# A four-layer graph network: maximum and row work moved in the attention preludes, the untaken general paths rewritten as loops, and the last scale and shift loaded one stage earlier

## The edit

1. In the preludes of `gat8` and `gat3`, each tile has one reduction with absolute values instead of a maximum and a minimum; the reduction behind them is one instead of three operations; the comparisons that form the flag are two operations instead of four (in all three preludes).
2. The low part of `b.row` is computed between two tiles, not at the end of the prelude.
3. `gamma` and `beta` are loaded with the other weights of the last GAT, during the MLP of L2.
4. The general paths, which don't run on these inputs: VectorE's program of `gat_rowwise` loops over the 11 row tiles, which were unrolled (ScalarE's 11 tiles stay unrolled), and the two-sided network gets a function of its own, `gated_steps_general`, with loops over tiles and steps on every engine. `deg` becomes 1408 columns wide, and GpSimd fills its last 54.

```diff
+            def row_low():
+                dve.wait_ge(hi_ok, 1)
+                dve.tensor_tensor(b.row[32:32 + H, :], rowf[:, :], b.row[0:H, :].bitcast(F32),
+                                  ALU.subtract).then_inc(row_ok, 1)
...
             def peak(t):
                 dve.wait_ge(val_ok, t + 1)
-                for n, op in enumerate((ALU.max, ALU.min)):
-                    dve.tensor_reduce(peaks[:, n, t:t + 1], vals[:, t, :, 0:O], axis=AX.XY, op=op).then_inc(peak_ok, 1)
+                dve.tensor_reduce(peaks[:, t:t + 1], vals[:, t, :, 0:O], axis=AX.XY, op=ALU.max,
+                                  apply_absolute_value=True).then_inc(peak_ok, 1)
...
                     if t >= 2:
                         low(t - 2)
+                    if t == 5:
+                        row_low()
...
             else:
                 for t in range(early - 1, NT):
                     peak(t)
-                dve.wait_ge(peak_ok, 2 * NT)
-                c_.done(dve.tensor_reduce(absmax[:, 0:1], peaks[:, 0, :], axis=AX.X, op=ALU.max))
-                c_.step(dve.tensor_reduce(absmax[:, 1:2], peaks[:, 1, :], axis=AX.X, op=ALU.min))
-                dve.scalar_tensor_tensor(out=absmax[:, 0:1], in0=absmax[:, 1:2], scalar=-1.0, in1=absmax[:, 0:1],
-                                         op0=ALU.mult, op1=ALU.max).then_inc(max_ok, 1)
+                    if t == early + 2:
+                        row_low()
+                dve.wait_ge(peak_ok, NT)
+                dve.tensor_reduce(absmax[:, 0:1], peaks[:, :], axis=AX.X, op=ALU.max).then_inc(max_ok, 1)
...
-            c_.done(dve.tensor_scalar(whmax[:, 1:2], whmax[:, 0:1], WH_LOW if H > 1 else ONE_LOW, None, ALU.is_ge))
-            c_.step(dve.tensor_scalar(whmax[:, 2:3], whmax[:, 0:1], WH_HIGH if H > 1 else ONE_HIGH, None, ALU.is_le))
-            c_.step(dve.tensor_tensor(whmax[:, 1:2], whmax[:, 1:2], whmax[:, 2:3], ALU.mult))
-            c_.step(dve.tensor_tensor(g.near[:, :], ok[0:1, 0:1], whmax[:, 1:2], ALU.mult))
-            dve.wait_ge(hi_ok, 1)
-            c_.step(dve.tensor_tensor(b.row[32:32 + H, :], rowf[:, :], b.row[0:H, :].bitcast(F32), ALU.subtract))
+            c_.step(dve.scalar_tensor_tensor(out=whmax[:, 1:2], in0=whmax[:, 0:1], scalar=WH_LOW if H > 1 else ONE_LOW,
+                                             in1=ok[0:1, 0:1], op0=ALU.is_ge, op1=ALU.mult))
+            c_.step(dve.scalar_tensor_tensor(out=g.near[:, :], in0=whmax[:, 0:1], scalar=WH_HIGH if H > 1 else ONE_HIGH,
+                                             in1=whmax[:, 1:2], op0=ALU.is_le, op1=ALU.mult))
+            dve.wait_ge(row_ok, 1)
...
# gat_rowwise, VectorE
-                for r in range(NT):
-                    base = first + S * (NT * h + r)
+                with dve.Fori(0, NT) as r:
+                    base = h * (S * NT) + r * S + first
...
# gated_network
-        gated_steps(nc, g, tag, sides, gw, bias, scale, deg, nm)
+        if sides == 1:
+            gated_steps(nc, g, tag, sides, gw, bias, scale, deg, nm)
+        else:
+            gated_steps_general(nc, g, tag, gw, bias, scale, deg, nm)
...
# gated_steps_general, TensorE
+            with pe.Fori(0, STEPS) as step:
+                with pe.Fori(0, NT) as t:
+                    pe.wait_ge(copied, step * NT + t + 1)
+                    for f in range(2):
+                        mm = pe.transpose(turned[:, f * 128:(f + 1) * 128], tile[:, f, :], g.ident[:, :])
+                    mm.then_inc(turn_mm, 1)
+                hold(pe, turn_lo, step * NT + NT + 1, passed)
+                with pe.Fori(0, NT) as c:
+                    for m in range(M):
+                        sum_tile(m, 0, c, True, False)
+                        with pe.Fori(1, NT - 1) as t:
+                            sum_tile(m, t, c, False, False)
+                        mm = sum_tile(m, NT - 1, c, False, True)
+                    mm.then_inc(sums_mm, 1)
...
# batchnorm_out
-            sp.dma_start(gb[0:2, :], gamma_dram.rearrange("(k p) -> k p", p=128)).then_inc(w_in, 16)
-            sp.dma_start(gb[2:4, :], beta_dram.rearrange("(k p) -> k p", p=128)).then_inc(w_in, 16)
...
-            pe.wait_ge(w_in, 32)
             pe.transpose(back[1][:, 0, 0:4], gb[:, :], g.ident[0:4, 0:4]).then_inc(gb_mm, 1)
...
# program
+        gb = s.sb("gb", [4, 128], F32)
+        loads3 += [(gb[2 * i:2 * i + 2, :], d[name].rearrange("(k p) -> k p", p=128))
+                   for i, name in enumerate(("L3_gamma", "L3_beta"))]
         mlp_norm(nc, g, "mlp2", weights2, ACT.Tanh, loads3)
```

More of the change, by code:

```diff
@@ L875, in gat_prelude @@
         whmax = s.sb("whmax", [1, 3], F32)
-        peaks = s.sb("peaks", [128, 2, NT], F32)
+        peaks = s.sb("peaks", [128, NT], F32)
         absmax = s.sb("absmax", [128, 2], F32)
@@ L885, in gat_prelude @@
         cleared, rows_ok, peak_ok, max_ok, max_mm = (s.sem(k) for k in ("cleared", "rows_ok", "peak_ok", "max_ok", "max_mm"))
-        vhi_ok, vlo_ok, vsq_ok = (s.sem(k) for k in ("vhi_ok", "vlo_ok", "vsq_ok"))
+        vhi_ok, vlo_ok, vsq_ok, row_ok = (s.sem(k) for k in ("vhi_ok", "vlo_ok", "vsq_ok", "row_ok"))
         block = s.block()
@@ L1729, in _ @@
                     dve.tensor_copy(drow[:, a:a + wd], bank[2 + c][:, 0:wd]).then_inc(d_ok, 1)
-                dve.wait_ge(d_ok, 3 * h + 3)
-                for r in range(NT):
-                    base = first + S * (NT * h + r)
-                    dve.wait_ge(a_ok, NT * h + r + 1)
-                    dve.tensor_scalar(e[:, 0:N], drow[:, 0:N], b.sd[:, r, bass.ds(h, 1)], None, ALU.add).then_inc(v, 1)
-                    dve.tensor_scalar(bias[:, 0:N], g.A[:, r, 0:N], -1.0, -NEG, ALU.add, ALU.mult).then_inc(v, 1)
+                hold(dve, d_ok, 3 * h + 3, passed)
+                with dve.Fori(0, NT) as r:
+                    base = h * (S * NT) + r * S + first
+                    dve.wait_ge(a_ok, h * NT + r + 1)
+                    dve.tensor_scalar(e[:, 0:N], drow[:, 0:N], b.sd[:, bass.ds(r, 1), bass.ds(h, 1)].rearrange("p r h -> p (r h)"), None, ALU.add).then_inc(v, 1)
+                    dve.tensor_scalar(bias[:, 0:N], g.A[:, bass.ds(r, 1), 0:N].rearrange("p r i -> p (r i)"), -1.0, -NEG, ALU.add, ALU.mult).then_inc(v, 1)
                     dve.wait_ge(v, base + 2)
@@ L1745, in _ @@
                     dve.tensor_scalar(neg[:, :], neg[:, :], -1.0, None, ALU.mult).then_inc(sc_ok, 1)
-                    dve.wait_ge(p_ok, NT * h + r + 1)
+                    dve.wait_ge(p_ok, h * NT + r + 1)
                     dve.reciprocal(inv[:, :], total[:, :]).then_inc(v, 1)
@@ L1749, in _ @@
                     dve.tensor_scalar(p[:, 0:N], p[:, 0:N], inv[:, 0:1], None, ALU.mult).then_inc(pn_ok, 1)
-                    dve.wait_ge(t_mm, NT * h + r + 1)
+                    dve.wait_ge(t_mm, h * NT + r + 1)
                     for q in range(3):
@@ L2022, in gated_network @@
         scale = s.sb("scale", [128, 3], F32)
-        deg = s.sb("deg", [128, sides, N], F16)
+        deg = s.sb("deg", [128, sides, NP], F16)
         nm = [s.sb(f"nm{i}", [128, NT, D], F16) for i in range(2)]
@@ L2063, in _ @@
             pool.memset(one16[:, :], 1.0).then_inc(one_ok, 1)
+            pool.memset(deg[:, :, N:NP], 0.0).then_inc(one_ok, 1)
             if sides == 1:
@@ L2487, in _, with gated_steps_general, cols, tile_of @@
             each_step(dve, whole)
-def batchnorm_out(nc, g, raw, H, O, gamma_dram, beta_dram, out_dram):
+def gated_steps_general(nc, g, tag, gw, bias, scale, deg, nm):
+    M, W, STEPS = 4, 128, 5
+    with ExitStack() as ctx:
+        s = Scope(nc, ctx, "step" + tag)
+        uv = [s.sb(f"uv{p}", [128, M, W], F16) for p in range(2)]
+        st = [s.sb(f"st{p}", [128, 2, W], F16) for p in range(2)]
+        rs = [s.sb(f"rs{p}", [128, 2, W], F16) for p in range(2)]
+        rsf, r, z = (s.sb(k, [128, 2, W], F32) for k in ("rsf", "r", "z"))
+        tile = s.sb("tile", [128, 2, W], F32)
+        turned = s.ps("turned", [128, 2 * W], F32)
+        sums = s.ps("sums", [128, M, W], F32)
+        rz = s.ps("rz", [128, 4, W], F32)
+        hb = s.ps("hb", [128, 4, W], F32)
+        turn_mm, turn_hi, turn_lo, sums_mm, uv_hi, uv_lo, rz_mm, h_mm = (
+            s.sem(k) for k in ("turn_mm", "turn_hi", "turn_lo", "sums_mm", "uv_hi", "uv_lo", "rz_mm", "h_mm"))
+        biased, gate_out, rs_ok, rs_hi, rs_lo, upd, new_ok, copied, passed = (
+            s.sem(k) for k in ("biased", "gate_out", "rs_ok", "rs_hi", "rs_lo", "upd", "new_ok", "copied",
+                               "passed"))
+        block = s.block()
+        def cols(c):
+            return bass.ds(c * W, W)
+        def tile_of(buffer, t, at):
+            return buffer[:, bass.ds(t, 1), at].rearrange("p r i -> p (r i)")
+        @block.sync
+        def _(sp):
+            sp.sem_inc(passed, 1)
+        @block.gpsimd
+        def _(pool):
+            pool.sem_inc(turn_lo, 1)
+            pool.sem_inc(new_ok, 1)
+            with pool.Fori(0, STEPS) as step:
```

(102 more changed lines are left out.)

## The program it belongs to

```python
h = relu(layernorm(x)); x = x + L0(h, adj, W)     # cosine attention
h = relu(layernorm(x)); x = x + L1(h, adj, ...)   # GAT with 8 heads of 64, then GAT with 1 head of 256, then an MLP
h = relu(layernorm(x)); x = x + L2(h, adj, ...)   # 5 steps of a gated graph network, then an MLP
h = relu(layernorm(x)); x = x + L3(h, adj, ...)   # GAT with 8 heads of 32, then a batch norm

# a GAT head:
Wh = h @ W; e = leaky_relu(src[:, None] + dst[None, :], 0.2)
attn = softmax(where(adj > 0, e, NEG), axis=-1); out = attn @ Wh
# the batch norm that ends L3:
h_prime = gamma * (h_prime - mean) * rsqrt(var + EPS) + beta
return relu(h_prime)
```

## Where the time went without the edit

| | |
|---|---|
| time, median of 3 | 1174.36 us (1173.3 to 1175.32) |
| the profiled execution | 1172.78 us, span 1171.0 us, mean granted clock 0.928 |
| PE busy | 979.5 us (84%), 7735 matmuls |
| DVE busy | 743.1 us (63%), 1234 instructions |
| ACT busy | 503.6 us (43%), 873 instructions |
| POOL busy | 253.2 us (22%), 192 instructions |
| queue q8 and q14, instruction | 43 packets, 0.70 MB and 35 packets, 0.29 MB |

### Its profile

One profiled execution on the slowest core, in us unless ns is written; L12 is line 12 of the kernel. 1 busy time (PEld: TensorE's weight loads), 2 busy tenths in 40 slices (PEclk: granted clock), 3 DMA queues, 4 the chain that ended last, 5 costly groups with the idle time before them and its releaser, 6 DMA issues. The chain is left out here.

```text
span 1171.0 us, 20094 instructions
## 1 busy us (share of the span) xinstructions
PE 979.5 (84%) x7735; PEld 689.4 (59%) x7735; DVE 743.1 (63%) x1234; ACT 503.6 (43%) x873; POOL 253.2 (22%) x192
## 2 busy tenths in 40 slices
PE   5679955799998687979799899998999967469883
PEld 4558822699997555837545455454554535268883
DVE  4666466898986647737415645356463537599964
ACT  5653234667663644553323333233332324444532
POOL 1000001688883000020000000000000020168870
PEclk9889987899999798979889999999999989779997
DMA  8000010000000100050000000000000000000001
GB/s 299 9 1 1 1 38 0 1 1 0 0 1 2 29 1 1 1 154 9 1 1 1 0 0 0 0 0 1 0 0 0 1 15 6 1 2 1 0 3 49
DMA packets 14634, 18.45 MB, mean 16 GB/s; under 512 B 4346, under 2 KB 12434, under 8 KB 14556
## 3 DMA queue, kind: packets, MB, share of 16 engines
q1 hardware_dynamic: 14284, 17.20, 4.4%
q10 hardware_dynamic: 272, 0.26, 0.1%
HBM read 16.07 MB, written 1.39 MB: 15 GB/s over the span
## 5 line engine op out<-in xcount | busy, mean ns | idle before, releaser
L1305 DVE SCALAR_TENSOR_TENSOR gat8h_neg<-gat8h_row,gat_hj,g_AT 128x586 f16<-128x586 f32 (+1 forms) x176 | 146.8, 914 | 20.3 <-PE gat8h_ag L1161 15.6
L1152 PE MATMUL gat8h_ag<-gat8h_vv,gat8h_neg 128*128 128x260 f16 x792 | 146.1, 276 | 10.3 <-ACT gat8h_vv L1253 10.3
L1154 PE MATMUL gat8h_ag<-gat8h_vv,g_AT 128*128 128x130 f16 x792 | 141.2, 221 | 0.0
L2227 PE MATMUL steps_sums<-g_AT,ggnns_nm 128*128 128x512 f16 (+1 forms) x660 | 131.7, 359 | 9.6 <-DVE ggnns_nm L2452 6.8
L2254 PE MATMUL steps_gate<-steps_uv,ggnns_gw 128*128 128x512 f16 (+1 forms) x540 | 115.1, 354 | 0.0
L1532 DVE SCALAR_TENSOR_TENSOR gat3h_neg<-gat3h_row,gat_hj,g_AT 128x1354 f16<-128x1354 f32 x72 | 110.7, 1617 | 6.1 <-ACT gat3h_copied L1491 5.6
L1395 PE MATMUL gat3h_ag<-gat3h_vv,gat3h_neg 128*128 128x132 f16 x968 | 94.2, 224 | 20.5 <-DVE gat3h_neg L1532 9.0
L2227 PEld LDWEIGHTS steps_sums<-g_AT,ggnns_nm 128*128 128x128 f16 x660 | 64.4, 99 | 74.6 <-DVE ggnns_nm L2452 8.1
L1395 PEld LDWEIGHTS gat3h_ag<-gat3h_vv,gat3h_neg 128*128 128x128 f16 x968 | 89.7, 99 | 25.2 <-DVE gat3h_neg L1532 11.0
L1396 PE MATMUL gat3h_ag<-gat3h_vv,g_AT 128*128 128x66 f16 x968 | 93.3, 195 | 0.0
L1152 PEld LDWEIGHTS gat8h_ag<-gat8h_vv,gat8h_neg 128*128 128x128 f16 x792 | 77.6, 98 | 23.3 <-DVE gat8h_neg L1305 10.6
(11 more groups left out here) (414 smaller groups left out, 2023.4 us busy)
## 6 DMA issues: line engine op xcount, KB each, us to landing
cos_space<-in_adj_dram SPq DMA_DIRECT2D x6, 677.0 KB, 16.0
cos_early<-in_adj_dram SPq DMA_DIRECT2D x4, 677.0 KB, 10.8
out_dram<-g_x SPq DMA_DIRECT2D x5, 256.0 KB
g_x<-in_x_dram SPq DMA_DIRECT2D x2, 512.0 KB, 5.1
l_mw<-in_L_lin_dram SPq DMA_DIRECT2D x2, 512.0 KB, 4.0
pre_wst<-in_r_WT_dram SPq DMA_DIRECT2D x1, 768.0 KB, 6.7
pre_wst<-in_z_WT_dram SPq DMA_DIRECT2D x1, 768.0 KB, 8.5
pre_wst<-in_h_WT_dram SPq DMA_DIRECT2D x1, 768.0 KB, 9.6
```

Source lines behind the costliest of these rows:

```text
L1152: pe.matmul(out[:, 0:4 * V1], neg[c][:, t, off:off + 128], vv[e][:, t, 0:4, :], start=t == 0, stop=False)
L1154: pe.matmul(out[:, 2 * V1:4 * V1], g.AT[:, t, i * 128:(i + 1) * 128], vv[e][:, t, 4:6, :], start=False, stop=False)
L1305: dve.scalar_tensor_tensor(out=neg[c][:, t, 0:valid[c]], in0=line(c), scalar=hj[:, t, bass.ds(h, 1)], in1=g.AT[:, t, starts[c]:starts[c] + ...
L2227: mm = pe.matmul(sums[number[("sum", c, m)] % 2][:, 0:w], nm[p][:, t, f * 128:(f + 1) * 128], adj[:, t, a:a + w], start=t + p == 0, stop=t ...
```

## Forecast, written ahead of the run

VectorE was taken to hold up the prelude ends and the starts behind jumps, where it loads code. Preludes 6.2 us plus jumps 5 us make 11.2 us, so 1163.2 us, 8 times in 10 between 1157.5 and 1169.0 us.

## On the chip

The edit saved 0.69% of the run time.

The changed kernel takes 1167.11 us in the median, against 1174.84 us for the kernel before. The ratio of the runs is 0.9931 (95% interval 0.9909 to 0.9953), a gain of 8.1 us (5.5 to 10.7 us). One run of the changed kernel took 5552 us, which no run here explains; it is in the median and not in the ratio, and the median of the other five is 1165.49 us. The profiled execution took 1163.14 us, with a span of 1161.3 us, 9.7 us shorter than before, at the same mean granted clock (0.928).

What follows compares the result with a forecast made beforehand.

Steps and rivals of the forecast that it cites:

- The two causes that it named: Less VectorE work at the ends of the three preludes, 6.2 us; a shorter jump over the general path, about 5 us.
- Moving row's low part and shortening the chains for maximum and flag: Preludes of gat8, gat1 and gat3: 2.4, 1.9 and 1.9 us saved, 6.2 us in all.
- the low part's move in gat3: End of gat3's prelude: the 1.61 us low part, moved between tiles, leaves the path; part of gat3's 1.9 us.
- the early reductions gain nothing: Preludes: the halved reductions of the early tiles end before the scores arrive and give nothing.
- VectorE starts late behind a long jump: Behind gat3 2.7 of 3.88 us is code loading; some 2 us back behind gat8, 1 behind gat1; weighted about 5 us.
- The prefetched gamma and beta are needed so that their transfer doesn't take VectorE's place: Behind gat3: TensorE waits for them until 1149.24 us; prefetched, they don't replace VectorE's late start as the limit.
- The jump over the two-sided gated network stays long, so nothing is counted there: Jump over the gated network: it stays long despite the change, so no gain is counted.
- The strongest way to the other side: Changed code layout makes hot loops or other jumps wait for code, costing more than preludes give, say 1178 us; slower 0.03.

## Looking back

### Why the prediction was right, and where its sum was too large

The prediction was 1163.2 us, 11.2 us faster, with a range of 1157.5 to 1169.0 us. Measured were 1167.11 us and a gain of 8.1 us (5.5 to 10.7 us). The two causes that it named are the two that carry the gain.

**The main cause: less work at the end of the preludes, and starts of VectorE that are no longer late behind a long jump.** With the general paths as they were and all else changed, the kernel took 1169.45 us (ratio to before 0.9966, 0.9948 to 0.9985); with the preludes as they were and all else changed, 1168.53 us (0.9953, 0.9935 to 0.9972); with both changed, the ratio is 0.9931. Taken times 1174.84 us, each part alone gives 4.0 us (1.8 to 6.1) and 5.5 us (3.3 to 7.6), and the whole 8.1 us.

**Moving row's low part and shortening the chains for maximum and flag: 6.2 us predicted, 5.4 us shown on VectorE.** The preludes fell by 2.17 us in gat8, 2.14 us in gat1 and 1.11 us in gat3, where 2.4, 1.9 and 1.9 us were predicted. In gat8 it went as forecast: the last reduction ended 30.6 us behind the start of the prelude before and after, the low part's 1.61 us are gone from the end, and the chains are 0.5 us shorter (0.7 us predicted). The mis-sized term is the low part's move in gat3, put at about 1.2 us (1.9 less 0.7). Gat3's reductions are short (two in 0.75 us), and the low part of 1.62 us, put ahead of the last two tiles, delays them. With the low part put back to the end in gat3 alone, the last reduction ended 23.1 us behind the start of the prelude instead of 24.5 us, and the prelude took 26.52 us in place of 26.31 us, so there the move itself is worth 0.2 us, and the rest comes from the halved last reductions and the shorter chains. How much that rest is, one pair of profiles doesn't fix: gat3's prelude took 27.4, 28.6 and 27.9 us in the three profiles with the old preludes and 26.3 to 26.5 us in the four with the new ones. That the early reductions gain nothing was right: VectorE's wait for the score rows behind them grew from 2.1 to 3.3 us in gat8.

**VectorE starts late behind a long jump: right behind gat8 and gat3, wrong behind gat1.** The prediction read 2.7 of the 3.88 us behind gat3 as loading of code, and expected 2 us behind gat8 and 1 us behind gat1, weighted to 5 us in all. Shown are 2.47, 1.81 and 0 us, 4.28 us in all. Behind gat3 VectorE had taken the branch and began 3.00 us later, and 0.54 us later in the changed kernel. With 176 fills that never run added to the looped path, the starts behind gat8 and gat3 were late again (3.7 and 4.7 us against 1.4 us) and the kernel took 1170.17 us (ratio 0.9975, 0.9960 to 0.9990), apart from the 0.9931 (0.9909 to 0.9953) of the changed kernel, which shows that length alone does it. That the engine loads code in this time is inferred: over the span the instruction queue q14 brought 34 to 36 packets in the four profiles with late starts behind gat8 and gat3 and 29 in the four others. The step that failed is gat1: its 4.6 us were not a late start of VectorE but the wait for TensorE's and ScalarE's last tiles and the barrier, as the row's releaser said. VectorE took the branch there at 497.65 us and began 0.53 us later. The same fills made that start 3.1 us later, so there was no such wait to remove.

**The prefetched gamma and beta are needed so that their transfer doesn't take VectorE's place: wrong.** With them loaded in the last stage again, TensorE waited until 3.3 us behind VectorE's end of gat3 and its transposes began 0.8 us later than with the prefetch, but from there to the end of the span it was 22.5 us either way, since VectorE's division of the tiles (3.78 us) is the slower one. It cost the sum nothing.

**The jump over the two-sided gated network stays long, so nothing is counted there: the nothing came out, but not for that reason.** The jump became short. In the program of that path VectorE has about 260 entries before and 90 after, TensorE 1370 and 280. VectorE's late start went with it (4.4 us of wait before, 1.8 us after). But TensorE sets that stage, and its start stayed late: its first matmul came 5.0 and 5.4 us behind VectorE's last operation. Its time goes into the branch (PEldq is TensorE's sequencer), before and after:

```profile
L2007 PEldq COMPARE_BRANCH  x1: 3546/3546/3546, 953.6 to 953.6; - x1
```

```profile
L2013 PEldq COMPARE_BRANCH  x1: 4041/4041/4041, 943.7 to 943.7; - x1
```

The branch behind gat3 took TensorE 0.4 us. So loops in the path that isn't taken don't help every engine, and why they didn't here stays open.

**A late start that neither kernel removes.** Behind the first layer, whose other path the change leaves as it was (VectorE has some 200 entries in it), VectorE's next record comes 3.7 us behind its branch in both kernels (149.76 to 153.42 us before, 149.46 to 153.18 us after), where ScalarE and SyncE take 0.1 us. There it is a step of the next barrier that comes late, and all engines wait for it, so that the rows of waits name the barrier and not "issue". No run shows what a shorter path would give there.

**What the sum left out: the clock can give some of it back.** TensorE's granted clock falls to 0.50 (1.2 GHz) at the end of the prelude, when its tiles are done, and rises to 1.00 (2.4 GHz) in the fast path. In gat8 the rise came 52.5 us behind the start of the prelude before and 52.4 us after, although the fast path began 2.2 us earlier. The windows from 215.3 to 217.3 us show it at about the same absolute time, before and after:

```profile
215.30:217.30 2.00, 2.00 (x19) 1.69 (x17) 2.00 (x4) 0.85 (x2) 2.00 (x2) 0.76 0.00 0
```

```profile
215.30:217.30 2.00, 2.00 (x24) 1.77 (x22) 2.00 (x3) 0.40 (x2) 0.00 (x0) 0.86 0.00 0
```

So in this pair part of the time that the prelude saves is spent at half clock in the fast path, and gat8's fast path took 175.8 us instead of 174.8 us (from VectorE's first operation to the end of its third-last). It isn't always so. Three profiles with the old prelude gave 174.8, 174.9 and 174.9 us; of five with the new one, three gave 175.8 to 176.1 us, and two, where the clock rose 2.5 us sooner, 174.6 and 174.7 us and so kept the whole saving. In gat3 the rise came 19.5 us behind the start of the fast path instead of 17.8 us (18.2 and 18.8 us in the two other profiles with the old prelude), and in the four profiles with the low part amid the tiles the clock also dipped near the end, for about 3 us: 125.3 to 125.5 us instead of 123.3 to 123.8 us. With the low part last and no dip it was 124.0 us, so the dip is worth about 1.3 us of it. Against 5.4 us on VectorE, 1.0 and 2.0 us of fast path came back in the profiled execution. The Trainium skill (TensorE: Matmul & The Clock Gate, "What's actually happening") says that the throttled state is the default and that activity releases it. The trace agrees as far as the clock fell when TensorE's tiles were done and rose again in the fast path. What sets the time of the rise and the dip stays open. So does the exact share: between old and new preludes the timed runs differ by 2.6 us, in line with 5.4 less 3.0 us, but their intervals overlap.

**The strongest way to the other side, hot loops or other jumps that wait for code after the layout moved, did not come.** The MLPs moved by -3.58 and +1.87 us, but the kernel before, profiled twice, moved there by 2.9 and 1.2 us by itself, with the clock, and the new times lie among those of the other profiles.

### What to carry to other kernels

Look at the first record of each engine behind a branch, the branch's own and the next barrier's too: an engine that starts 2 to 3 us behind the others with nothing to wait for ("issue") is likely loading code, and a general path that never runs can cost that time if it is long. Written as a loop it cost VectorE nothing behind two of the GATs, but TensorE's late start stayed, so look which engine sets the stage behind. Work moved ahead of an engine's last small operations delays them, so put it where that engine waits for longer than the work takes. Part of what is saved between two stretches of matmuls can be given back where the granted clock rises no sooner than before, so compare the stage behind as well as the one that got shorter, and profile the unchanged kernel twice before a stage's difference is called an effect.

### What the runs showed of the hardware

- 176 instructions that never run, about the length of 11 unrolled tiles, made one engine's start 2.3 us, 3.1 us and 3.3 us later behind three jumps.
- One branch took TensorE 3.5 us, and 4.0 us when its part of the path jumped over had been cut from some 1370 to 280 entries; another branch took it 0.4 us.
- Two profiles of one kernel differed by 2.9 us in a stage of 50 us, at granted clocks of 0.90 and 0.96, and by 1.2 us in one of 35 us.
- A maximum with absolute values over 128x512 took 675 ns in the mean, as the plain maximum and minimum did (675 ns): the absolute value cost no time.
